# Attention outputs turned by VectorE and placed by transfers, and the groups of a batch in a new order

### Which function is being tuned?

```python
def layernorm(x): return (x - mean(x)) / sqrt(var(x) + 1e-5)      # last axis
# x: (32, 512, 512) fp32, adj: (512, 512) with a diagonal of ones
h = maximum(layernorm(x), 0)
q, k, v = (reshape(h @ W + b, (32, 512, 8, 64)) for W, b in ((Wq, bq), (Wk, bk), (Wv, bv)))
s = einsum('bihd,bjhd->bhij', q, k) / sqrt(64) + where(adj == 0, -1e9, 0)
x = x + reshape(einsum('bhij,bjhd->bihd', softmax(s), v), (32, 512, 512))
h = maximum(layernorm(x), 0)
norm_adj = adj * rsqrt(deg)[:, None] * rsqrt(deg)[None, :]
x = x + einsum('nm,bmo->bno', norm_adj, h @ weight) + bias
```

### What does the change do?

VectorE now turns a head's 128 x 512 output in 32 x 32 blocks out of the bank (`turn_out`), one instruction for each head. Four transfers for each head, of 64 KB each, put the blocks in place (`exchange_out`), so that both parts, high and low, lie beside each other for each token. GpSimd adds the two parts, multiplies by the inverted sums (`make_attention`) and adds to `acc` (`add_attention`), in three instructions of 128 x 256 for each head. The 16 PE transposes of a batch, the 8 copies of ScalarE, the 8 sums, the 3 divisions and the 8 small multiply-adds of VectorE are gone. An output bank is free for its next head once VectorE has turned it. In the order of the groups K3 and Q3 stand ahead of V2 and V3, and X and G are ordered anew; the tables of steps follow. The statistics of the second norm come one step later.

The title given with the change also says that VectorE computes variance and sign of the mean; the diff leaves those two instructions as they were.

```diff
 ORDER = (
-    ("L", 0, -2), ("L", 1, -2), ("K", 2, 0), ("L", 2, -2), ("Q", 2, 0), ("L", 3, -2), ("V", 2, 0), ("V", 3, 0),
-    ("K", 3, 0), ("Q", 3, 0), ("G", 0, -1), ("X", 0, 1), ("G", 1, -1), ("X", 1, 1), ("G", 2, -1), ("X", 2, 1),
-    ("X", 3, 1), ("G", 3, -1), ("K", 0, 1), ("Q", 0, 1), ("V", 0, 1), ("V", 1, 1), ("K", 1, 1), ("Q", 1, 1),
+    ("L", 0, -2), ("L", 1, -2), ("K", 2, 0), ("L", 2, -2), ("Q", 2, 0), ("L", 3, -2), ("K", 3, 0), ("Q", 3, 0),
+    ("V", 2, 0), ("V", 3, 0), ("X", 0, 1), ("X", 1, 1), ("G", 0, -1), ("X", 2, 1), ("G", 1, -1), ("X", 3, 1),
+    ("G", 2, -1), ("K", 0, 1), ("G", 3, -1), ("Q", 0, 1), ("V", 0, 1), ("V", 1, 1), ("K", 1, 1), ("Q", 1, 1),
...
-X1_STATS = (5, 5, 6, 6)
-X1_RSTD = 7
-X1_APPLY = (8, 8, 10, 11)
-X1_HI = (9, 9, 11, 12)
-X1_LO = (10, 10, 12, 14)
-X_STATS = (26, 27, 28, 29)
+X1_STATS = (6, 6, 7, 7)
+X1_RSTD = 8
+X1_APPLY = (9, 9, 10, 11)
+X1_HI = (10, 10, 11, 12)
+X1_LO = (11, 12, 12, 14)
+X_STATS = (26, 27, 29, 30)
...
-ADD_BV = (15, 18, 20, 22)
-ACC_LOAD = (11, 11, 13, 14)
-K_DOUBLE = {6: (2, 0), 15: (3, 0), 25: (0, 1), 31: (1, 1)}
+ADD_BV = (18, 20, 22, 26)
+ACC_LOAD = (12, 13, 13, 15)
+K_DOUBLE = {6: (2, 0), 13: (3, 0), 24: (0, 1), 31: (1, 1)}
...
-LAST_STORE = {25: 0, 27: 1, 29: 2, 31: 3}
-
-
-INSTEAD = {("K", 0, 1): ("L", 0, -1), ("Q", 0, 1): ("L", 1, -1), ("V", 0, 1): ("L", 2, -1), ("V", 1, 1): ("L", 3, -1)}
+LAST_STORE = {26: 0, 28: 1, 30: 2, 31: 3}
+
+
+INSTEAD = {("Q", 0, 1): ("L", 0, -1), ("V", 0, 1): ("L", 1, -1), ("V", 1, 1): ("L", 2, -1), ("K", 1, 1): ("L", 3, -1)}
...
-AFTER_HAD = ((0, ("L", 3, -2)), (1, ("L", 1, -2)), (2, ("L", 2, -2)))
+AFTER_HAD = ((0, ("L", 2, -2)), (1, ("L", 3, -2)), (2, ("L", 1, -2)))
...
-def pair_after(n, later):
-
-    h = head_after(n, later)
-    return h // 2 if h is not None and h % 2 == 1 else None
-
-
-DIRECT = (3,)
-DIVIDED = PAIRS - len(DIRECT)
-
-
-def divided(p):
-
-    return p - sum(d < p for d in DIRECT)
-
-
-JOIN_LAG = (2, 2, 2, 2)
-
-
-def joined(b, n, first):
-
-    for p in range(PAIRS):
-        if pair_after(n, JOIN_LAG[p]) in (p, p - PAIRS):
-            return ours(b, pair_after(n, JOIN_LAG[p]), PAIRS, first)
+TURN_AT = (7, 11, 15, 21, 24, 28, 31, 35)
+MOVE_AT = (8, 12, 19, 22, 26, 28, 31, 35)
+MAKE_AT = (15, 16, 22, 24, 28, 30, 34, 37)
+ADD_AT = (18, 19, 23, 25, 29, 31, 34, 37)
+
+
+def heads_at(table, b, n, first):
+
+    return [(b - m // GB, h) for h, m in enumerate(table) if m % GB == n and not (first and m >= GB)]
...
-        osum = sb("osum", [P, 2, TB, P])
+        stage = sb("stage", [P, 4, TB, 32])
+        landed = sb("landed", [P, 2, 4, TB, 32])
...
+            def exchange_out(b, h):
+
+                sp.wait_ge(o_turned, HEADS * b + h + 1)
+                sp.sem_inc(sp_gate, 1)
+                need(sp, att_added, HEADS * b + h - 1)
+                for q in range(4):
+                    sp.dma_start(landed[:, h % 2, q].rearrange("p i r -> p (i r)"),
+                                 stage[32 * q:32 * q + 32].rearrange("c b i r -> c b (i r)")).then_inc(o_landed, 16)
...
+                    for done_head in heads_at(MOVE_AT, b, n, first):
+                        exchange_out(*done_head)
...
-                    if h % 2 == 0:
-                        need(pe, o_done, HEADS * b + h - 1)
-                    else:
-                        pair_left(pe, b, h // 2 - 1)
+                    need(pe, o_turned, HEADS * b + h - 1)
...
-            def turn_out(b, p):
-
-                pe.wait_ge(o_done, HEADS * b + 2 * p + 2)
-                for i in range(TB):
-                    mm = nc.tensor.transpose(o_bank[1][:, P * i:P * i + P], osum[:, p % 2, i], ident[:])
-                mm.then_inc(o_turned, 1)
...
-            def o_lower_half(b, h):
-
-                act.wait_ge(pv_done, HALVES * b + 2 * (h + 1))
-                bb, p = (b, h // 2 - 2) if h > 3 else (b - 1, PAIRS - 2 + h // 2)
-                if p in DIRECT:
-                    need(act, o_turned, PAIRS * bb + p + 1)
-                else:
-                    need(act, att_added, DIVIDED * bb + divided(p) + 1)
-                rows = slice(HD * (h % 2), HD * (h % 2) + HD)
-                nc.scalar.copy(osum[rows, h // 2 % 2].rearrange("p i n -> p (i n)"), o_bank[h % 2][HD:P, :]).then_inc(o_lower, 1)
...
-            def o_add(b, h):
-
-                dve.wait_ge(o_lower, HEADS * b + h + 1)
-                rows = slice(HD * (h % 2), HD * (h % 2) + HD)
-                both = osum[rows, h // 2 % 2].rearrange("p i n -> p (i n)")
-                nc.vector.tensor_tensor(both, o_bank[h % 2][0:HD, :], both, ALU.add).then_inc(o_done, 1)
+            def turn_out(b, h):
+
+                dve.wait_ge(pv_done, HALVES * b + 2 * (h + 1))
+                nc.vector.sem_inc(dve_gate, 1)
+                need(dve, o_landed, 64 * (HEADS * b + h))
+                nc.vector.transpose(stage[:], o_bank[h % 2][:].rearrange("p (i c b) -> p b i c", i=TB, b=4)).then_inc(o_turned, 1)
 
             def invert_sums(b, p):
                 dve.wait_ge(exp_done, 2 * TB * (PAIRS * b + p + 1))
                 nc.vector.reciprocal(sums[:, 2 * p:2 * p + 2], sums[:, 2 * p:2 * p + 2]).then_inc(rsums_done, 1)
-
-            def normalise_out(b, p):
-                dve.wait_ge(rsums_done, PAIRS * b + p + 1)
-                dve.wait_ge(o_turned, PAIRS * b + p + 1)
-                nc.vector.tensor_tensor(
-                    osum[:, p % 2].rearrange("p i (h d) -> p i h d", d=HD),
-                    o_bank[1][:].rearrange("p (i h d) -> p i h d", i=TB, d=HD),
-                    sums[:, 2 * p:2 * p + 2].rearrange("p h i -> p i h").unsqueeze(3).to_broadcast([P, TB, 2, HD]),
-                    ALU.mult).then_inc(att_done, 1)
-
-            def add_pair(b, p):
-                dve.wait_ge(rsums_done, PAIRS * b + p + 1)
-                dve.wait_ge(o_turned, PAIRS * b + p + 1)
-                dve.wait_ge(acc_biased, PAIRS * b + p + 1)
-                for i in range(TB):
-                    for e in range(2):
-                        cols = slice(P * p + HD * e, P * p + HD * e + HD)
-                        last = nc.vector.scalar_tensor_tensor(
-                            acc[:, i, cols], o_bank[1][:, P * i + HD * e:P * i + HD * e + HD],
-                            sums[:, 2 * p + e, i:i + 1], acc[:, i, cols], ALU.mult, ALU.add)
-                last.then_inc(pair_added, 1)
-
-            def join(b, p):
-                invert_sums(b, p)
-                if p in DIRECT:
-                    add_pair(b, p)
-                else:
-                    normalise_out(b, p)
...
+                        for done_head in heads_at(TURN_AT, b, n, first):
+                            turn_out(*done_head)
+                        if n % HEADS == 5:
+                            invert_sums(b, n // HEADS)
...
-            def add_attention(b, p):
-                pool.wait_ge(att_done, DIVIDED * b + divided(p) + 1)
-                pool.wait_ge(acc_biased, PAIRS * b + p + 1)
-                cols = slice(P * p, P * p + P)
-                nc.gpsimd.tensor_tensor(acc[:, :, cols], acc[:, :, cols], osum[:, p % 2], ALU.add).then_inc(att_added, 1)
+            def make_attention(b, h):
+
+                pool.wait_ge(o_landed, 64 * (HEADS * b + h + 1))
+                mine = landed[:, h % 2, 0:2]
+                nc.gpsimd.tensor_tensor(mine, mine, landed[:, h % 2, 2:4], ALU.add).then_inc(o_summed, 1)
+                pool.wait_ge(rsums_done, PAIRS * b + h // 2 + 1)
+                pool.wait_ge(o_summed, HEADS * b + h + 1)
+                nc.gpsimd.tensor_tensor(mine, mine, sums[:, h].unsqueeze(1).unsqueeze(3).to_broadcast([P, 2, TB, 32]),
+                                        ALU.mult).then_inc(att_made, 1)
+
+            def add_attention(b, h):
+                pool.wait_ge(att_made, HEADS * b + h + 1)
+                pool.wait_ge(acc_biased, PAIRS * b + h // 2 + 1)
+                to = acc[:, :, HD * h:HD * h + HD].rearrange("p i (q r) -> p q i r", q=2)
+                nc.gpsimd.tensor_tensor(to, to, landed[:, h % 2, 0:2], ALU.add).then_inc(att_added, 1)
...
+                    early = n == MAKE_AT[HEADS - 1] % GB
+                    if part_of and not early:
                         pt_lo_part(*part_of)
                     for p in range(PAIRS):
                         if ADD_BV[p] == n:
                             add_bv(b, p)
-                    done_pair = ours(b, pair_after(n, 4), PAIRS, first)
-                    if done_pair and done_pair[1] not in DIRECT:
-                        add_attention(*done_pair)
+                    for done_head in heads_at(MAKE_AT, b, n, first):
+                        make_attention(*done_head)
+                    for done_head in heads_at(ADD_AT, b, n, first):
+                        add_attention(*done_head)
+                    if part_of and early:
+                        pt_lo_part(*part_of)
...
```

(45 more changed lines are left out.)

### What does the profiler show before the change?

The page is one execution under the profiler, slowest core; times in us unless marked ns, Lnnn a source line. Parts: engine busy times, 40 slices in busy tenths (PEclk is TensorE's granted clock), DMA queues, the critical chain, the costliest instruction groups (busy, mean ns, idle before and its releaser), DMA issues.

```text
span 2944.6 us, 58953 instructions
## 1 busy us (share of the span) xinstructions
PE 2879.7 (98%) x16400; PEld 2500.3 (85%) x16400; DVE 2547.6 (87%) x5489; ACT 2226.7 (76%) x4116; POOL 1914.6 (65%) x1131
## 2 busy tenths in 40 slices
PE   6899999999999999999999999999999999999997
PEld 5788888888888888888888888888888888888885
DVE  6888888888888888888888888888888888888884
ACT  5878777877777877777777777777777777777873
POOL 2667666667666676666676666676666666566763
PEclk9999999999999999999999999999999999999998
DMA  5656555665655665656666556656566656566562
GB/s 154 167 141 164 148 149 146 157 158 146 163 143 149 159 162 142 159 144 150 153 163 150 149 146 155 157 146 163 143 152 153 163 142 155 147 155 153 146 152 68
DMA packets 374716, 442.68 MB, mean 150 GB/s; under 512 B 44176, under 2 KB 306320, under 8 KB 374672
## 3 DMA queue, kind: packets, MB, share of 16 engines
q1 hardware_dynamic: 374672, 442.15, 60.0%
HBM read 72.88 MB, written 33.55 MB: 36 GB/s over the span
## 4 chain that ended last, share of the span: by engine, by line
PE 91%; DVE 3%; DMA 2%; SPq 2%; issue 1%; ACT 1%; POOL 1%; DVEq 0%; POOLq 0%; ACTq 0%
PE group_bank L424 56%; PE score_bank L480 15%; PE o_bank L504 15%; PE o_bank L514 2%; PE group_bank L468 2%; DMA KS<-KS 1%; SPq L369 1%; DVE blocks L775 1%; DVE score_bank L765 0%; SPq L360 0%; POOL PTLO L1003 0%; DVE KS L742 0%; DVE stats L818 0%; DVE hT L750 0%; ACT hn L630 0%
## 5 line engine op out<-in xcount | busy, mean ns | idle before, releaser
L1003 POOL TENSOR_TENSOR PTLO<-PTLO,PTHI 128x1024 fp32r<-128x1024 f32 x512 | 1232.1, 2406 | 736.6 <-ACT PTHI L612 736.1
L605 ACT ACTIVATE score_bank<-score_bank,nmin 128x512 f32<-128x512 f32 x1024 | 678.4, 663 | 413.7 <-DVE nmin L765 401.9
L765 DVE CUSTOM_DVE_ANT_0 score_bank<-score_bank,mask 128x512 f32<-128x512 f32 x1024 | 711.3, 695 | 243.5 <-PE score_bank L480 230.9
L775 DVE STREAM_TRANSPOSE blocks<-score_bank 128x512 f32<-128x512 f32 x1024 | 728.3, 711 | 62.4 <-ACT score_bank L605 58.3
L480 PE MATMUL score_bank<-KS,QS 128*128 128x512 f32 x2048 | 654.7, 401 | 24.6 <-DVE blocks L775 10.2
L504 PE MATMUL o_bank<-PTHI,VS 128*128 128x256 f32 x2048 | 540.0, 286 | 8.3 <-POOL PTLO L1003 8.2
L612 ACT CAST PTHI<-PTLO 128x1024 fp32r<-128x1024 f32 x512 | 537.3, 1049 | 14.1 <-DMA PTLO<-blocks 7.1
L504 PE MATMUL o_bank<-PTLO,VS 128*128 128x256 f32 x2048 | 531.3, 281 | 0.0
L504 PEld LDWEIGHTS o_bank<-PTHI,VS 128*128 128x128 f32 x2048 | 387.7, 189 | 43.4 <-POOL PTLO L1003 5.9
L504 PEld LDWEIGHTS o_bank<-PTLO,VS 128*128 128x128 f32 x2048 | 386.6, 189 | 31.7
L424 PE MATMUL group_bank<-AT,H 128*128 128x512 f32 x1524 | 400.2, 398 | 9.7 <-DVE H L941 9.4
(11 more groups left out here) (78 smaller groups left out, 3438.5 us busy)
## 6 DMA issues: line engine op xcount, KB each, us to landing
PTLO<-blocks SPq DMA_DIRECT2D x2048, 128.0 KB, 2.7
KS<-KS SPq DMA_DIRECT2D x256, 256.0 KB, 4.1
hn<-in_x_dram SPq DMA_DIRECT2D x128, 256.0 KB, 3.8
acc<-in_x_dram SPq DMA_DIRECT2D x128, 256.0 KB, 2.9
out_dram<-res SPq DMA_DIRECT2D x128, 256.0 KB, 2.6
blocks<-in_L_gnn_Wk_dram SPq DMA_DIRECT2D x1, 1024.0 KB, 8.2
res<-in_L_gnn_Wq_dram SPq DMA_DIRECT2D x1, 1024.0 KB, 10.4
acc<-in_adj_dram SPq DMA_DIRECT2D x1, 1024.0 KB, 12.6
```

Source lines behind the costliest of these rows:

```text
L605: nc.scalar.activation(scores[:], scores[:], ACT.Exp, scale=-1.0, bias=nmin[:, h, i:i + 1], accum_out=sums[:, h, i:i + 1]).then_inc(exp_do ...
L765: nc.vector.tensor_tensor_reduce(scores[:], scores[:], mask[:, i], 1.0, 3.4e38, ALU.add, ALU.min, nmin[:, h, i:i + 1]).then_inc(masked, 1)
L775: nc.vector.transpose(to[:, :, :, i % 2], score_bank[score_place(m)][:].rearrange("p (j c b) -> p b j c", j=TB, b=4)).then_inc(turned, 1)
L1003: nc.gpsimd.tensor_tensor(PTLO[:, k % 4], PTLO[:, k % 4].bitcast(F32), PTHI[:, k % 2].rearrange("p m q r -> p q m r").bitcast(F32), ALU.su ...
```

### How long did it take before?

| | |
|---|---|
| time, median of 3 runs | 2946.5 us (2946.32 to 2948.31) |
| profiled execution | 2946.38 us, span 2944.6 us |
| PE busy | 2879.7 us, 98% of the span |
| VectorE busy | 2547.6 us, 87% |
| ScalarE busy | 2226.7 us, 76% |
| GpSimd busy | 1914.6 us, 65% |
| DMA | 442.68 MB, queue 1 holds 60.0% of 16 engines' span |
| granted TensorE clock, mean | 0.993 of full speed |

### What did the forecast say?

PE was taken to bound the kernel, busy 88.99 of 89 us in a middle batch. Sum: 2946.5 - 70 (transposes) + 6 (GpSimd) + 3 (launch end) = 2885 us, with 2866 to 2930 in 8 of 10 cases.

### What happened to the run time?

New time over old: 1.0588, so slower.

The kernel takes 3121.9 us (median of 4 runs, 3114.09 to 3123.04) beside 2946.7 us before: 1.0588 times the time, 95% interval 1.0569 to 1.0606. It is 5.9% slower, about 175 us or 5.5 us for each batch.

What follows compares the result with a forecast made beforehand.

Steps and rivals of the forecast that it cites:

- the transfers are off the path on average: DMA transfers: 2 MB more over the 13.6 MB of a batch, 153 GB/s in 89 us, off the path on average.
- PE loses 57 to 77 us, of which 70 count: PE without its 16 output transposes a batch: 57 to 77 us less over 32 batches, 70 us taken in the sum.
- The upper end: The 77 us of PE's gain over 32 batches, from the transposes' busy time of 2.4 us a batch.
- The 3 us set down for the end of the launch: Last head at launch end: one turn, a 2.7 us transfer and three GpSimd instructions replace a shorter chain, 3 us more.
- GpSimd goes from 59 to about 73 us of a batch: GpSimd: 24 instructions of 256 columns, 17.5 us, for 3.9 us removed; about 73 us of an 87 us batch.
- The 6 us allowed for its effect: Steps 5 to 15, GpSimd nearly full and its lows release PE: about 0.2 us a batch, 6 us lost.
- VectorE falls by some 4 us a batch: VectorE: eight 0.67 us sums become eight turns of about 0.71 us; divisions and small multiply-adds go; some 4 us less.
- The rival named in the forecast: Last head late at statistics; VectorE and GpSimd slip, PE waits over 2.5 us a batch: about 2960 us; slower 0.16.

### Why was the prediction wrong?

The forecast was 2885 us, 2.1% faster, in a range of 2866 to 2930 us; measured were 3121.9 us, 5.9% slower than 2946.7.

**The main cause, which the forecast left out.** The change issues 32 more transfers in a batch from SyncE, and each holds SyncE for 0.60 us: 19 us of a batch of 89. SyncE takes its instructions in order, and the same queue issues the transfers of the attention weights, each set of which ScalarE, GpSimd and in the end PE wait for, and the copies of K, which PE's scores wait for. In the kernel before, SyncE had 1000 us of waiting in hand ahead of the weights' transfers, in the kernel after 411 us; what is left isn't where it is needed. PE waited 49.7 us for the copies of K where it had waited 8.5 us, and 42.6 us for the low parts of the weights where it had waited 8.2 us; in all its idle time grew from 64.9 to 216.5 us. With the four transfers of a head replaced by one plain copy of the same bytes, which doesn't put the blocks in place, and everything else of the change kept, the kernel took 2917.1 us beside 2946.0: the three further issues of each head cost about 205 us. The same with one transfer in packets of 512 B, as small as the change's, took 2917.7 us; four plain copies in packets of 2 KB took 3108.5 us. These two don't put the blocks in place either. So it is the number of issues, not bytes or packets. And the kernel before with nothing but 32 such transfers a batch added, which no engine reads, went from 2946.0 to 3072.1 us. That is 126 us for 32 issues more, where the 24 further ones cost 205 in the change; the rest needs something else of the change beside the issues, in part GpSimd's work (below), and what the new order adds wasn't tried.

**That the transfers are off the path on average, as they grow by 2 MB over the 13.6 MB of a batch,** was the step that failed. It priced a transfer by its bytes, on the DMA engines, and took only the landing time of 2.7 us for its latency. The bytes were right (442.7 to 509.9 MB), and the engines did have room on average (60.0% to 65.5% of the span). But SyncE, which the table of busy engines doesn't show since issues aren't counted as busy, was put at nothing. The trace of before had its rows: 2048 issues of the weights with a median of 0.605 us are 39 us of a batch, a set of four takes it 2.5 us, and its wait for turned weights was 31 us a batch. Nineteen new microseconds would have fitted in those 31, had they fallen where SyncE waits. They come in sets of 2.4 us in fixed places of an ordered program, and some meet the weights' sets.

**That PE loses 57 to 77 us, of which 70 count,** was right in kind and too large. With one plain copy for each head the whole change gave 29 us (2946.0 to 2917.1). In the profiled executions PE's busy time fell by 41.5 us (2879.7 to 2838.2), and its idle time rose by 16.0 (64.9 to 80.9). The upper end came from PE's busy time by line, in which one matmul overlaps the next: the lines add up to over 3,800 us in a span of 2944.6. What made the new idle time in that run wasn't tried; its chain still has 8% of SyncE's queue and 6% of the DMA. The 3 us set down for the end of the launch weren't measured by themselves.

**That GpSimd goes from 59 to about 73 us of a batch** held: 72.2 us from 1000 to 1096 us, with 740, 615 and 741 ns for its three instructions of 256 columns where 0.73 us was estimated (a straight line through its two sizes gives 0.745). The 6 us allowed for its effect were too few in the kernel as it ran: without the sum and the product it took 3065.2 us, 57 us less. That shows that GpSimd's work adds to the delay, not that it started it, since with one plain copy for each head it is all there and the kernel is faster than before.

**That VectorE falls by some 4 us a batch** held only where the issues were few: its busy time fell from 2547.6 to 2424.0 us with one plain copy for each head, 3.9 us a batch, and to 2491.7 us in the kernel after, 1.7 us a batch. The difference is about the time that one of its small instructions spends blocked by GpSimd, told at the end.

**The rival named in the forecast**, a late last head that makes VectorE hold back and PE wait, at about 2960 us, had the sign right and the place wrong. VectorE's statistics waited 8.5 us for the last head over the whole launch.

**The order of the groups and the later steps** are in the kernel with one plain copy for each head as well, which is faster than before; they are not the cause of the loss by themselves. What they are worth, alone or together with the 32 issues, wasn't tried.

**The granted clock** is a smaller part. Its mean was 0.993 before, 0.989 after, 0.985 with the unread transfers added, and 0.992 with one plain copy for each head. Taking what is missing to 1 as lost time, an estimate from these means and the spans gives some 14 us more lost than before in the kernel after, and some 25 us with the unread transfers. It fell below 1.00 in the middle of the launch, where the kernel before had 1.00: from 960 to 980 us it was 0.95 (part of the stretch at 1.2 and not at 2.4 GHz), with PE busy 17.24 of the 20 us before and 17.83 of these 20. The gaps of PE may have lowered it; no run shows that by itself.

**Moved to ScalarE, the issue time followed.** With the 32 transfers issued by ScalarE the kernel took 3164.9 us, slower still: ScalarE sat idle for 498 us behind its own issues of 0.63 us. The Trainium skill, "DMA: Bandwidth & Descriptors", section "Issuing engines are not separate DMA queues", says that starting DMAs from several engines saves only the sequencer's time to initiate them, which it calls usually small beside the DMA itself. Here the trace has 0.60 us of issue for 2.1 us to landing, and that time decided the case: the measurement decides.

### What carries over to other kernels?

Before work is moved to transfers, price the issue as well as the bytes: count the issues of the queue in one batch, multiply by the duration in its own rows (0.60 us here), and compare with what that queue waits now, since that is its slack. A sum of the slack isn't enough: here 617 us of issues were added to a queue that had waited 1000 us, and 175 us were lost. A queue that runs in order is late for whoever stands behind the new set, so look at which of its transfers the critical chain needs, and what else stands in the same step. Four transfers of 64 KB held SyncE for 2.4 us, one of 256 KB for 0.51 to 0.63 us. Moving the issues to ScalarE, which computes, took the same time from it.

### What did the runs show of the hardware?

How long an issue held SyncE hardly went with its bytes: 0.603 us for 64 KB and 0.605 us for 128 KB, both spread from 32 partitions to 128, 0.505 us for a plain copy of 256 KB, and 0.33 to 0.38 us for a load of 256 KB from HBM (L360 and L354 of the kernel before). Splitting the plain copy's 256 KB in packets of 512 B rather than 2 KB made it 0.628 us, and cost nothing in the time of the kernel (2917.7 and 2917.1 us). With four issues for each head the kernel with packets of 512 B took 3121.9 us and that with 2 KB 3108.5 us, at 0.603 and 0.590 us for an issue; 1024 times that difference is 13 us as well.

A tiny VectorE instruction can wait for a long one of GpSimd. In the timeline of the kernel after:

```profile
1014.60 2.42 POOL L936 TENSOR_TENSOR PTLO<-PTLO,PTHI 128x1024 fp32r<-128x1024 f32 x1
1014.66 2.37 DVE L757 SCALAR_TENSOR_TENSOR var<-mv 128x4 f32<-128x4 f32 x1
...
1017.03 0.69 DVE L723 CUSTOM_DVE_ANT_0 score_bank<-score_bank,mask 128x512 f32<-128x512 f32 x1
```

The variance step on 128 x 4 elements lasts 2.37 us, and ends with GpSimd's instruction that had begun 0.06 us ahead of it; it holds up the next mask. From 600 to 1800 us this happened to 13 of 26 of these steps in the kernel after, each time behind a GpSimd instruction of L936. In the kernel before and with one plain copy for each head none of 27 began during a GpSimd instruction, and they took about 0.16 us. The Trainium skill, "SBUF — State Buffer", section "SBUF: two separate sides", describes VectorE and GpSimd as sharing a port pair under an exclusive lock, which a VectorE instruction with two SBUF inputs and a GpSimd instruction that reads SBUF contend for, the later one blocked to the end. The step does read two operands of SBUF, and the trace agrees. With the transfers issued by ScalarE all 26 steps began during a GpSimd instruction and ended with it: 1.61 to 1.99 us behind one of 2.4 us, and 0.54 to 0.56 us behind one of 0.61 us. In the kernel after, the delay put the two side by side, as with one plain copy for each head they don't meet; it adds some 2.2 us of VectorE's time a batch, and how much of the 175 us that is wasn't measured by itself.
